# Layer 3's two attentions: context with the values stationary in four column groups and transposed back, two of four mask products on GpSimd

## What was changed

The context product now has a head's values stationary (128 x 32: 16 values, a column of ones, 15 of zeros) and the 128 transposed probabilities' columns moving. The four heads of a chunk go to the four groups of 32 PSUM partitions, so a chunk's context comes out transposed; it is copied to SBUF and transposed back on TensorE before VectorE normalises it. The transposed probabilities of all four chunks have buffers of their own. For chunks 1 and 3 ScalarE copies the scores times 0.25 from PSUM to SBUF, and GpSimd multiplies them by the mask in place; VectorE keeps this for chunks 0 and 2. The copies of the probabilities are one and a half on ScalarE and two and a half on VectorE; before, they were three and one. The order of TensorE's and VectorE's streams changes as shown.

```diff
-        self.l3_v = [sb(f"l3_values{i}", 20, 17) for i in range(2)]
+        self.l3_v = [sb(f"l3_values{i}", 16, 32) for i in range(2)]
...
-    CONTEXT = ["context", "output"]
+    CONTEXT = [("context", 0), ("context", P), ("output", 0), ("scores1", 0)]
+    ROWS = ["probsT0", "context"]
...
-        bank = g.claim(e, self.BANKS[k], self.scaled.at(k + 1))
+        bank = g.claim(e, self.BANKS[k], (self.quarter if k % 2 else self.scaled).at(k // 2 + 1))
...
-        bank = g.claim(e, f"probsT{k % 2}", self.pt.at(k + 1))
+        bank = g.claim(e, f"probsT{k % 2}", (self.pt_act.at(1), self.pt_dve.at(1), self.pt_dve.at(2),
+                                             self.pt_act.at(2))[k])
         for h in range(4):
+            if k == 3 and h == 2:
+                bank = g.claim(e, "filler", self.pt_dve.at(3))
             e.wait_ge(*self.exp.at(4 * k + h + 1))
             mm = e.transpose(bank[:, h * P:h * P + P], g.sm[:, k, h * P:h * P + P], g.ident)
         mm.then_inc(self.t_full.sem, 1)
 
     def context(self, e, k):
-        g = self.g
-        half = k // 2
+
+        g = self.g
+        name, at = self.CONTEXT[k]
         if k == 0:
             e.wait_ge(self.v, 1)
-        e.wait_ge(*self.pt.at(k + 1))
-        if k % 2 == 0:
-            g.claim(e, self.CONTEXT[half], self.ctx.at(half + 1))
+        if k in (0, 3):
+            e.wait_ge(*self.pt_act.at(k // 3 + 1))
+        if k > 0:
+            e.wait_ge(*self.pt_dve.at(k))
+        if k != 1:
+            g.claim(e, name, (self.cu_act.at(1), None, self.cu_act.at(2), self.cu_dve.at(1))[k])
         for s in range(4):
-            head, at = 8 * (s // 2) + 2 * k + s % 2, 64 * (4 * (k % 2) + s)
-            stream = self.values.rearrange("p g n -> p (g n)")[:, 17 * head:17 * head + 64]
-            mm = e.matmul(g.bank[self.CONTEXT[half]][:, at:at + 64], g.PT[:, k % 2, s * P:s * P + P],
-                          stream, start=True, stop=True)
+            head = 8 * (s // 2) + 2 * k + s % 2
+            mm = e.matmul(g.bank[name][32 * s:32 * s + 32, at:at + P], self.values[:, head, :],
+                          g.PT[:, k, s * P:s * P + P], start=True, stop=True)
         mm.then_inc(self.c_full.sem, 1)
+
+    def context_back(self, e, half):
+
+        g = self.g
+        e.wait_ge(*self.cu_act.at(half + 1))
+        bank = g.claim(e, self.ROWS[half], self.ctx.at(half + 1))
+        for k in (2 * half, 2 * half + 1):
+            if k == 3:
+                e.wait_ge(*self.cu_dve.at(1))
+            mm = e.transpose(bank[:, (k % 2) * P:(k % 2) * P + P], g.cu[:, k * P:k * P + P], g.ident)
+        mm.then_inc(self.b_full.sem, 1)
...
-            if k >= 1:
+            if 1 <= k < 3:
                 self.context(e, k - 1)
+        self.context_back(e, 0)
+        self.context(e, 2)
+        self.context(e, 3)
         self.context_transpose(e, 0)
-        self.context(e, self.N - 1)
+        self.context_back(e, 1)
         self.output(e, 0)
         self.context_transpose(e, 1)
         self.output(e, 1)
...
     def act_attend(self, e):
         g = self.g
+        for k in (1, 3):
+            e.wait_ge(*self.s_full.at(k + 1))
+            e.activation(g.sm[:, k, :], g.bank[self.BANKS[k]][:, :], ACT.Copy, scale=0.25)\
+                .then_inc(self.quarter.sem, 1)
         for k in range(self.N):
             for h in range(4):
                 e.wait_ge(*self.nmax.at(4 * k + h + 1))
                 s = g.sm[:, k, h * P:h * P + P]
                 e.activation(s, s, ACT.Exp, bias=self.nm[:, k, h:h + 1], scale=-1.0).then_inc(self.exp.sem, 1)
-            if k in (1, 2):
-                self.act_probs(e, k - 1)
-        self.act_probs(e, 3)
+            if k == 1:
+                e.wait_ge(*self.t_full.at(1))
+                e.activation(g.PT[:, 0, :], g.bank["probsT0"][:, :], ACT.Copy).then_inc(self.pt_act.sem, 1)
+        e.wait_ge(*self.c_full.at(2))
+        e.activation(g.cu[:, 0:D], g.bank["context"][:, 0:D], ACT.Copy).then_inc(self.cu_act.sem, 1)
+        e.wait_ge(*self.t_full.at(4))
+        e.activation(g.PT[:, 3, 0:D], g.bank["probsT1"][:, 0:D], ACT.Copy).then_inc(self.pt_act.sem, 1)
+        e.wait_ge(*self.c_full.at(3))
+        e.activation(g.cu[:, D:D + P], g.bank["output"][:, 0:P], ACT.Copy).then_inc(self.cu_act.sem, 1)
         for half in range(2):
             e.wait_ge(*self.ct_full.at(half + 1))
             e.activation(g.cxT[:, half, :], g.bank[f"scores{half}"][:, 0:P], ACT.Copy).then_inc(self.cx.sem, 1)
-
-    def act_probs(self, e, k):
-        g = self.g
-        e.wait_ge(*self.t_full.at(k + 1))
-        if k >= 2:
-            e.wait_ge(*self.c_full.at(k - 1))
-
-            e.wait_ge(*self.pt.at(k))
-        e.activation(g.PT[:, k % 2, :], g.bank[f"probsT{k % 2}"][:, :], ACT.Copy).then_inc(self.pt.sem, 1)
...
+        def scale(k):
+
+            e.wait_ge(*self.s_full.at(k + 1))
+            e.scalar_tensor_tensor(out=self.heads(g.sm[:, k, :]), in0=self.heads(g.bank[self.BANKS[k]][:, :]),
+                                   scalar=0.25, in1=self.mask.unsqueeze(1).broadcast_to([P, 4, P]),
+                                   op0=ALU.mult, op1=ALU.mult).then_inc(self.scaled.sem, 1)
+
         def maxes(k):
 
-            e.wait_ge(*self.scaled.at(k + 1))
+            e.wait_ge(*(self.masked if k % 2 else self.scaled).at(k // 2 + 1))
             if k == 0:
                 e.wait_ge(self.am, 1)
             for h in range(4):
@@ -1458,20 +1490,16 @@
                 e.tensor_tensor_reduce(s, s, self.amask, -1.0, 3.0e38, ALU.add, ALU.min, self.nm[:, k, h:h + 1])\
                     .then_inc(self.nmax.sem, 1)
 
-        for k in range(self.N):
-            e.wait_ge(*self.s_full.at(k + 1))
-            e.scalar_tensor_tensor(out=self.heads(g.sm[:, k, :]), in0=self.heads(g.bank[self.BANKS[k]][:, :]),
-                                   scalar=0.25, in1=self.mask.unsqueeze(1).broadcast_to([P, 4, P]),
-                                   op0=ALU.mult, op1=ALU.mult).then_inc(self.scaled.sem, 1)
-            maxes(k)
-        e.wait_ge(*self.t_full.at(3))
-        e.wait_ge(*self.c_full.at(1))
-
-        e.wait_ge(*self.pt.at(2))
-        e.tensor_copy(g.PT[:, 0, :], g.bank["probsT0"][:, :]).then_inc(self.pt.sem, 1)
-        for half in range(2):
-            e.wait_ge(*self.c_full.at(2 * half + 2))
-            bank = g.bank[self.CONTEXT[half]][:, :].rearrange("p (n k) -> p n k", k=64)
+        def probs(k):
+
+            e.wait_ge(*self.t_full.at(k + 1))
+            at, bank = (D, "filler") if k == 3 else (0, f"probsT{k % 2}")
+            e.tensor_copy(g.PT[:, k, at:512], g.bank[bank][:, at:512]).then_inc(self.pt_dve.sem, 1)
+
+        def normalise(half):
+
+            e.wait_ge(*self.b_full.at(half + 1))
+            bank = g.bank[self.ROWS[half]][:, 0:D].rearrange("p (n k) -> p n k", k=32)
             rc = self.rc[:, 8 * half:8 * half + 8]
             e.reciprocal(rc, bank[:, :, 16]).then_inc(self.rec.sem, 1)
             e.wait_ge(*self.rec.at(half + 1))
@@ -1479,16 +1507,40 @@
                             bank[:, :, 0:16], rc.unsqueeze(2).broadcast_to([P, 8, 16]), ALU.mult)\
                 .then_inc(self.ctx.sem, 1)
 
+        scale(0)
+        maxes(0)
+        maxes(1)
+        scale(2)
+        maxes(2)
+        maxes(3)
+        probs(1)
+        probs(2)
+        probs(3)
+        normalise(0)
+        e.wait_ge(*self.c_full.at(4))
+        e.tensor_copy(g.cu[:, D + P:512], g.bank["scores1"][:, 0:P]).then_inc(self.cu_dve.sem, 1)
+        normalise(1)
...
-        e.memset(self.values[:, 0:16, 16:17], 1.0).then_inc(self.ones, 1)
-        e.memset(self.values[:, 16:20, :], 0.0).then_inc(self.ones, 1)
+        e.memset(self.values[:, :, :], 0.0).then_inc(self.ones, 1)
+        e.wait_ge(self.ones, 1)
+        e.memset(self.values[:, :, 16:17], 1.0).then_inc(self.ones, 1)
...
+    def pool_attend(self, e):
+
+        g = self.g
+        for k in (1, 3):
+            e.wait_ge(*self.quarter.at(k // 2 + 1))
+            s = self.heads(g.sm[:, k, :])
+            e.tensor_tensor(s, s, self.mask.unsqueeze(1).broadcast_to([P, 4, P]), ALU.mult)\
+                .then_inc(self.masked.sem, 1)
...
-            for norm in norms3:
+            for norm, layer in zip(norms3, last):
                 norm.pool_rstd(e)
+                layer.pool_attend(e)
```

More of the change, by code:

```diff
@@ L120, in __init__ @@
         self.PT = sb("small_probsT", 4, 512)
-        self.l1_cu = sb("l1_contextT", 512)
+        self.cu = sb("small_contextT", 512)
         self.small_ctx = sb("small_context", D)
@@ L747, in pe_back @@
                 e.wait_ge(self.cu_dve, 2)
-            mm = e.transpose(bank[:, h * P:h * P + P], g.l1_cu[:, h * P:h * P + P], g.ident)
+            mm = e.transpose(bank[:, h * P:h * P + P], g.cu[:, h * P:h * P + P], g.ident)
         mm.then_inc(self.b_full, 1)
@@ L814, in act_contextT @@
         e.wait_ge(self.b_full, 1)
-        e.activation(g.l1_cu[:, 0:D], g.bank["output"][:, 0:D], ACT.Copy).then_inc(self.cu_act, 1)
```

(15 more changed lines are left out.)

## What the kernel has to compute

```python
def attention(q, k, v, mask):
    scores = jnp.einsum('bhqd,bhkd->bhqk', q, k) / jnp.sqrt(jnp.float32(HD))
    scores = scores * mask - 10000.0 * (1.0 - mask)
    probs = jax.nn.softmax(scores, axis=-1)
    return jnp.einsum('bhqk,bhkd->bhqd', probs, v)
...
x = hidden + merge_heads(attention(q, k, v, ltor_mask)) @ w_ao + b_ao
x = x + merge_heads(attention(q2, k2, v2, cross_mask)) @ w_co + b_co
x = x + gelu(layernorm(x) @ w1 + b1) @ w2 + b2
```

## Where the time went without the edit

| | before |
|---|---|
| median of 3 runs | 233.2 us (230.74 to 234.82) |
| profiled execution, its own time | 231.8 us |
| its span, slowest core (core 1) | 228.9 us |
| spans of the eight cores | 223.9 to 228.9 us |
| granted TensorE clock of the cores | 0.970 to 1.000 |
| TensorE matmul busy | 207.2 us, 91% of the span |
| VectorE busy | 106.7 us, 47% |
| ScalarE busy | 103.6 us, 45% |
| GpSimd busy | 43.0 us, 19% |

### One profiled run, no edit

The page is one execution under the profiler, slowest core; times in us unless marked ns, Lnnn a source line. Parts: engine busy times, 40 slices in busy tenths (PEclk is TensorE's granted clock), DMA queues, the critical chain, the costliest instruction groups (busy, mean ns, idle before and its releaser), DMA issues.

```text
span 228.9 us, 3963 instructions; the slowest of 8 cores (223.9 to 228.9 us)
## 1 busy us (share of the span) xinstructions
PE 207.2 (91%) x1402; PEld 167.5 (73%) x1402; DVE 106.7 (47%) x355; ACT 103.6 (45%) x340; POOL 43.0 (19%) x66
## 2 busy tenths in 40 slices
PE   7999999999989789697999899999986999799985
PEld 6877767786748365475998788997775858579784
DVE  0068777757534565436233432334422276458310
ACT  2155555556312475512875215854362237128450
POOL 1011113254108177001222100322000000000000
PEclk9999999999999999999999999999999589967999
DMA  6999999999988997323500016999300000000000
GB/s 154 289 296 347 340 214 280 332 331 334 346 298 281 284 316 243 95 87 104 177 0 0 3 47 227 291 328 325 161 3 0 0 4 0 0 0 3 0 0 23
DMA packets 9954, 37.54 MB, mean 164 GB/s; under 512 B 1104, under 2 KB 1616, under 8 KB 9296
## 3 DMA queue, kind: packets, MB, share of 16 engines
q1 hardware_dynamic: 9648, 35.20, 48.8%
q0 software_dynamic: 288, 2.10, 2.6%
HBM read 37.16 MB, written 0.13 MB: 163 GB/s over the span
## 4 chain that ended last, share of the span: by engine, by line
PE 71%; DVE 11%; ACT 8%; issue 6%; DMA 2%; POOL 2%; DVEq 0%; POOLq 0%
PE output L1090 6%; PE project L315 6%; PE filler L956 5%; PE filler L1046 3%; PE filler L325 3%; PE project L1046 3%; PE output L1229 3%; PE scores L1058 3%; PE filler L952 2%; ACT work L443 2%; PE scores L338 2%; PE context L1077 2%; DMA rows_and_weight_ring<-in_first 2%; PE context L366 2%; PE project L952 2%
## 5 line engine op out<-in xcount | busy, mean ns | idle before, releaser
L443 ACT ACTIVATE work<-scores,stats 128x256 f32<-128x256 f32 x32 | 14.9, 477 | 15.2 <-DVE stats L486 15.2
L578 POOL TENSOR_TENSOR stats<-stats,minus_half 128x1 f32<-128x1 f32 x7 | 3.8, 541 | 74.1 <-DVE stats L574 74.1
L956 PEld LDWEIGHTS filler<-ctxT,rows_and_weight_ring 128*128 128x128 f32 x128 | 15.3, 192 | 3.0 <-issue 2.7
L1090 PE MATMUL output<-rows_and_weight_ring,l_contextT 128*128 128x256 f32 x64 | 16.7, 388 | 0.8 <-DVE l_contextT L1171 0.6
L315 PEld LDWEIGHTS project<-rows_and_weight_ring 128*128 128x128 f32 x112 | 15.0, 211 | 3.1 <-issue 1.9
L956 PE MATMUL filler<-ctxT,rows_and_weight_ring 128*128 128x128 f32 x128 | 15.7, 276 | 1.3 <-DVE l_values L979 0.9
L1186 POOL TENSOR_TENSOR work<-work,stats 128x256 f32<-128x256 f32 x16 | 9.8, 611 | 37.9 <-DVE stats L1165 37.9
L315 PE MATMUL project<-rows_and_weight_ring 128*128 128x128 f32 x112 | 15.5, 297 | 0.8 <-DMA rows_and_weight_ring<-in_first 0.8
L1143 ACT ACTIVATE work<-scores,stats 128x129 f32<-128x129 f32 x32 | 11.5, 365 | 10.4 <-DVE stats L1161 10.3
L514 POOL TENSOR_TENSOR work<-work,stats 128x512 f32<-128x512 f32 x8 | 8.3, 1039 | 39.5 <-DVE stats L501 39.5
L1407 ACT ACTIVATE masked_scores<-masked_scores,stats 128x128 f32<-128x128 f32 x32 | 10.2, 392 | 11.7 <-DVE stats L1458 11.7
(11 more groups left out here) (228 smaller groups left out, 490.3 us busy)
## 6 DMA issues: line engine op xcount, KB each, us to landing
rows_and_weight_ring<-in_l_v SPq DMA_DIRECT2D x12, 512.0 KB, 16.9
rows_and_weight_ring<-in_l_qk SPq DMA_DIRECT2D x8, 512.0 KB, 13.7
rows_and_weight_ring<-in_l_k SPq DMA_DIRECT2D x8, 512.0 KB, 18.7
rows_and_weight_ring<-in_l_q SPq DMA_DIRECT2D x8, 512.0 KB, 5.5
rows_and_weight_ring<-in_l_o SPq DMA_DIRECT2D x8, 512.0 KB, 7.3
rows_and_weight_ring<-in_l_m SPq DMA_DIRECT2D x8, 512.0 KB, 11.7
l_value_rows<-in_l_rows SPq DMA_DIRECT2D x2, 1024.0 KB, 26.8
work<-in_l_rows POOLq DMA_DIRECT2D x2, 1024.0 KB, 9.7
```

The lines of the kernel that those rows point to most:

```text
L443: a = e.activation(self.E[:, n % 3, h, i, :], self.S(h)[:, i, :], ACT.Exp, bias=self.nm[:, n % 3, h, i:i + 1], accum_out=self.sums[:, n % ...
L956: mm = e.matmul(bank[:, h * P:h * P + P], w[:, c, h * P:h * P + P], g.cT[:, c, :], start=c == 0, stop=c == KC - 1)
L1090: mm = e.matmul(g.bank["output"][:, 0:D], self.pair(g.l2_cx[:, n % 2, :])[:, h, :], w[:, 2 * at + h, :], start=False, stop=n == NPAIR - 1 ...
```

## A guess before measuring

It took the attentions to be bound by a chain from the scores to the output projection, no engine being full for long. Gains of 0.6 to 0.7 us per attention, 1.3 for both, gave 231.7 us, range 229.0 to 234.0.

## On the chip

The edit cost 2.2% of the run time.

| | before | after |
|---|---|---|
| first comparison, median (runs) | 232.41 us (230.74 to 234.82, 4) | 237.12 us (236.28 to 237.72, 4) |
| ratio, 95% interval | | 1.0225 (1.0145 to 1.0305) |
| repeated later on one chip, median | 229.07 us (228.06 to 230.81, 7) | 232.96 us (232.75 to 233.63, 4) |
| ratio, 95% interval | | 1.0164 (1.0107 to 1.0222) |
| profiled execution, its own time | 231.8 us | 236.28 us |

The kernel became slower, by 1.6% in one comparison and 2.3% in the other. The forecast was 231.7 us, a gain of 1.3 us; the first comparison gave 237.12 us, outside the range of 229.0 to 234.0. The medians are of all runs, and a ratio compares only those outside the chip's second, slower state, so it is not always the quotient of two medians.

The account below looks back on a forecast made before the run.

Parts of the forecast that it names:

- VectorE loses two mask products and ScalarE a copy, and the last exponential ends 0.75 us earlier: Attentions, up to the last exponential: two mask products of about 0.6 us and a copy of about 0.5 us move.
- so it waits for nobody: Attentions, first chunk: GpSimd's product takes about 1.04 us beside VectorE's work and delays nothing.
- GpSimd beside VectorE slows the maxima: Attentions' maxima: with other causes, added links cost 1 us in each attention, 235.3 us; slower by over 2% 0.03.
- way to be slower: Attentions: lower clock for longer or slowed maxima, added links costing 1 us each, 235.3 us; slower by over 2% 0.03.
- A chunk of context costs 0.4 instead of 0.85 us: TensorE's context product: eight matmuls of 256 columns in four groups took 0.6 us, so a chunk costs about 0.4.
- Behind the last exponential the gains and the added links come out about even: Attentions' tail: shorter context against added copies, transpose back and semaphore steps; about even, perhaps 0.1 us worse.
- the 0.9 us put down for them: Behind the last exponential: the three context chunks run in a row lose some 0.9 us.
- 0.6 to 0.7 us gained in each attention: Sum of the gains up to the last exponential and the tail, for each attention; 1.3 us for both.
- TensorE with less to do is granted a lower clock: Attentions: lower clock for longer, among causes of 1 us lost in each, 235.3 us; slower by over 2% 0.03.
- On the profiled core the clock is low at the start of both attentions, and a shorter context is worth more there: Start of both attentions, profiled core: the clock fell, so TensorE's shorter context gains more; no size given.

Follow-up runs that it names:

- context part alone: The changed kernel with all four mask products on VectorE straight from the scores' bank, no scaled copy on ScalarE: 230.61 us against 230.12 us, ratio 1.0039.
- mask part alone: The kernel before with ScalarE's scaled copy and GpSimd's product for chunks 1 and 3, old context product and order: 241.37 us against 230.06 us, ratio 1.039.

## Looking back

### Why the prediction was wrong

The main cause: GpSimd's mask product and VectorE's maxima, which read both their inputs from SBUF, can't run side by side. A maximum begun while a product ran took 1.34 us instead of 0.28 us. With two products in each attention this held the chain up by 2.0 us, as the kernel with both products left out shows: the stretch from the first scaling of the scores to the end of the projection took 10.50 us, against 12.51 us with the products and 11.50 us before the change; that kernel was faster than before, ratio 0.991 (0.988 to 0.994), where the changed one is slower, 1.0225 and, repeated, 1.0164. Two unneeded products put beside the maxima of the old kernel made the last exponential end 2.1 us later in all 16 attentions of the eight cores, though nothing waited for their result.

A second loss stands on the first. While the maxima stood still, TensorE had nothing to transpose (busy 1.15 of 3.5 us), and its granted clock was then down, 0.74 in the mean of the next 3.5 us. It cost 0.6 to 0.9 us in most attentions that it hit and, in the first profile, 1.7 to 1.8 us in three; it hit 11 of the 16 attentions of the eight cores in the repeated run. With 16 added matmuls in each attention that kept TensorE active the clock stayed up and the maxima stayed slow. The ratio fell to 1.004 (1.001 to 1.007), which makes the stall look cheaper than it is: the median core still took 2.3 us more than before, as two longer attentions ask for, and the slowest only 0.9 us more, for a reason that was not isolated. In the repeated run the median core of the changed kernel took 3.2 us more than before (228.9 us against 225.7): 2.0 are the net of the two attentions at full clock (2 x (12.51 - 11.50)), and about 1.0 is the clock's (11 of 16 attentions, 0.7 us each in the mean). The slowest core took 3.9 us more; a core that the clock hits in both attentions has 2 x 0.8 us from it.

Point by point:

- *VectorE loses two mask products and ScalarE a copy, and the last exponential ends 0.75 us earlier.* In the kernel without GpSimd's products it ended 0.89 us earlier, counted from the first scaling (6.33 us against 7.22). With the four mask products back on VectorE, and ScalarE's copy still moved to VectorE, it was only 0.16 us earlier (7.06 us). The size was about right for both together.
- *GpSimd's product takes 1.04 us beside VectorE's first chunk, "so it waits for nobody".* This is the step that failed. VectorE waited for GpSimd; the last exponential ended 1.07 us later than before (8.29 us from the first scaling against 7.22). The prediction asked only whether the product would be ready in time for its reader and treated two engines with separate instruction streams as independent. It named "GpSimd beside VectorE slows the maxima" in its way to be slower, at 1 us for each attention together with other causes, but gave an end slower by over 2% only 3 in 100. That 1 us is near the measured net is luck: no row stood behind it. The product was mis-sized too: 1.31 to 1.41 us.
- *A chunk of context costs 0.4 instead of 0.85 us.* It took 0.36 us in the chain at full clock, and 0.59 at the lower one.
- *Behind the last exponential the gains and the added links come out about even.* Right for the changed kernel at full clock: 4.22 us from the last exponential to the statistics, 4.28 before. One term does not add up: three chunks at 0.45 us less each are 1.35 us, and the 0.9 us put down for them fits the two chunks that stood behind the last exponential before. With the context part alone it was 4.77 us, since VectorE's copies then stood behind more maxima; that kernel was 1.0039 (1.0007 to 1.007) of before.
- *0.6 to 0.7 us gained in each attention.* Without the products it was 1.0 us; with them, 1.0 us lost. The total was off by a little as well: 1.3 us off the 233.2 us of before gives 231.9 us and not 231.7.
- *TensorE with less to do is granted a lower clock.* The clock did fall, but the context product was not what made room for it: with the context part alone every attention ran at full clock, and with the mask part alone, on the old context product, the clock fell and the kernel took 1.039 (1.032 to 1.046) of before. The longest such stretch took 14.3 us with the shorter context and 18.0 us without, but the clock was also down for longer in the second.
- *On the profiled core the clock is low at the start of both attentions, and a shorter context is worth more there.* On that core the low clock ended 0.8 us before the first attention's first scaling and 4.7 us after the second's, ahead of every chunk of context in both. It cost 0.22 us (11.72 us against 11.50), so a shorter context had nothing to gain from it.

The trace of before had the warning. In layer 0 both engines normalise probabilities in SBUF with the same instruction at times (timeline of before, 15 to 40 us):

```profile
15.90 1.04 POOL L514 TENSOR_TENSOR work<-work,stats 128x512 f32<-128x512 f32 x1 [14.27 <-DVE stats L501]
...
16.70 0.79 DVE L514 TENSOR_TENSOR work<-work,stats 128x512 f32<-128x512 f32 x1
...
26.40 0.69 DVE L514 TENSOR_TENSOR work<-work,stats 128x512 f32<-128x512 f32 x1
...
31.14 1.04 POOL L514 TENSOR_TENSOR work<-work,stats 128x512 f32<-128x512 f32 x1 [5.04 <-DVE stats L501]
...
31.44 1.29 DVE L514 TENSOR_TENSOR work<-work,stats 128x512 f32<-128x512 f32 x1
...
38.03 1.04 POOL L514 TENSOR_TENSOR work<-work,stats 128x512 f32<-128x512 f32 x1 [5.85 <-DVE stats L501]
...
38.04 1.57 DVE L514 TENSOR_TENSOR work<-work,stats 128x512 f32<-128x512 f32 x1
```

Alone, VectorE's takes 0.69 us. Begun 0.80, 0.30 and 0.01 us after GpSimd's, it takes 0.79, 1.29 and 1.57 us: the earlier it begins, the longer it takes, and each time it ends 1.58 to 1.59 us after GpSimd's began. In layer 1, where VectorE's maxima read the scores from PSUM and only the mask from SBUF, they run beside a GpSimd product at full speed (the same timeline, 79 to 80 us):

```profile
79.03 1.04 POOL L911 TENSOR_TENSOR masked_scores<-masked_scores,stats 128x512 f32<-128x512 f32 x1 [5.68 <-DVE stats L843]
79.60 0.28 DVE L843 CUSTOM_DVE_ANT_0 masked_scores<-project,masks 128x128 f32<-128x128 f32 x1
```

The duration of 1.04 us that the prediction took is of this line of layer 1, where VectorE had one input in PSUM. In layer 3 the maxima read both scores and mask from SBUF.

The Trainium skill, page "SBUF — State Buffer", section "SBUF: two separate sides", states the rule: a VectorE instruction with two SBUF inputs and a GpSimd instruction that reads SBUF share a pair of ports as an exclusive lock, whoever starts first keeps it for the whole instruction, and the other "fully blocks". The trace agrees: 1.34 us when begun while a product runs, 0.28 us when begun between two, and 0.28 us with one input in PSUM. By that rule and the durations measured here, an estimate, two products hold VectorE up by some 2 us in each attention (2 x (1.34 - 0.28)), against the 1.0 us that the change gains there without them.

The Trainium skill, page "TensorE: Matmul & The Clock Gate", section "What's actually happening", says that the clock is set by how busy TensorE has been recently. The trace agrees: 1.15 of 3.5 us busy, then a lower clock; 3.50 of 3.5 busy, then 1.00. It was not so each time: in 5 of the 16 attentions of the repeated run the same stall was followed by no lower clock.

What stays open: the first comparison's ratio (1.0225) is above the repeated one (1.0164), with overlapping intervals. In the first profile the attentions began 2.7 us later in the median core and the store of the result took 3.2 us against 1.7, and neither was tied to the change. No run shows why the clock stayed down for longer in some attentions with the old context product (18.0 to 18.5 us each). Whether moving the products to a moment when VectorE reads from PSUM would keep the gain of 0.9% was not tried.

### What to carry to other kernels

Before work goes to GpSimd, look at what VectorE does at that moment, not only at whether the result is ready in time: a VectorE instruction with both inputs in SBUF stood still for a whole GpSimd product here (1.34 us instead of 0.28), one with an input in PSUM did not (0.28 us). Search the trace at hand for the two engines side by side and compare durations of the same line alone and beside the other. A stall on another engine can cost more than itself, by what it does to TensorE's clock: here the clock took about 1.0 us of the median core's 3.2, and 16 unneeded matmuls in the stall took the clock's part back, while the same matmuls without the stall cost 1.7 to 2.0 us in each attention.

### What the runs showed of the hardware that was not expected

- The hold-up is by the instruction: with none, one and two products the stretch took 10.50, 11.48 and 12.51 us, and a maximum begun just as one product had ended took 0.28 us. In three cases in layer 0 the instruction held up ended 1.58 to 1.59 us after GpSimd's began, though it had itself begun 0.01 to 0.80 us after it.
- TensorE's idle times of 0.5 to 0.9 us each, with single transposes between them, were followed by the lower clock in 11 of 16 attentions. What it costs depends on the work behind it and on how long it lasts: 0.6 to 1.8 us in an attention with the four-group context product; with the old one and the same stall 0.4 to 0.6 us at a mean clock of 0.88, 2.5 us at 0.79 and 4.9 us at 0.63 (18.5 us against 13.6 at full clock).
